# Eight-head attention: two heads in one pass of 48 f16 rows each, two query streams, masks in 64x64 blocks

**Profile.** How to read it: one execution, slowest core, us unless ns; L and a number is a source line. 1 busy time by engine, 2 the same in 40 slices (tenths; PEclk the granted TensorE clock), 3 DMA queues, 4 the chain that set the end, 5 groups by cost and what they waited for, 6 DMA issues and landing times.

```text
span 337.8 us, 4109 instructions; the slowest of 8 cores (333.9 to 337.8 us)
## 1 busy us (share of the span) xinstructions
PE 304.5 (90%) x1461; PEld 135.5 (40%) x1461; DVE 214.7 (64%) x449; ACT 155.1 (46%) x286; POOL 52.3 (15%) x32
## 2 busy tenths in 40 slices
PE   7698999969757499999999899999899999999995
PEld 2343444426411033323332333222464466644564
DVE  2854556367649848826884986432086877768762
ACT  1306334251700035576555655667314778246780
POOL 4106946098200000000000000000032000110000
PEclk9899999996967569999999999999999999999999
DMA  6988030300289500000000000000000000000000
GB/s 177 327 265 243 1 124 0 114 14 0 55 133 122 64 3 0 0 3 0 0 2 2 17 2 0 1 17 16 3 0 0 3 0 0 2 0 0 3 31 31
DMA packets 6099, 14.99 MB, mean 44 GB/s; under 512 B 1456, under 2 KB 1712, under 8 KB 6080
## 3 DMA queue, kind: packets, MB, share of 16 engines
q1 hardware_dynamic: 5984, 14.55, 17.8%
q0 software_dynamic: 96, 0.20, 0.2%
HBM read 10.63 MB, written 0.52 MB: 33 GB/s over the span
## 4 chain that ended last, share of the span: by engine, by line
PE 75%; DVE 10%; ACT 6%; issue 5%; DMA 2%; POOL 1%; SPq 0%; DVEq 0%; ACTq 0%
PE banks L1133 10%; PE banks L974 9%; PE banks L961 8%; PE banks L963 8%; PE banks L905 7%; PE banks L845 6%; PE banks L800 5%; PE banks L1040 3%; PE banks L834 3%; PE banks L1093 2%; PE banks L1043 2%; PE banks L855 2%; PE banks L857 2%; PE banks L856 2%; DVE xn L364 1%
## 5 line engine op out<-in xcount | busy, mean ns | idle before, releaser
L461 DVE CUSTOM_DVE_ANT_0 h_parts<-banks,noedge 128x1024 bf16<-128x1024 f32 x64 | 76.8, 1223 | 21.0 <-PE banks L905 18.6
L710 ACT ACTIVATE work<-banks 128x512 f32<-128x512 f32 x128 | 67.9, 601 | 46.7 <-PE banks L963 46.5
L905 PE MATMUL banks<-k_rows,q_rows 96*128 96x512 bf16 x128 | 43.2, 436 | 9.0 <-DMA k_rows<-kp 5.8
L961 PE MATMUL banks<-noedge_t,identb_s 128*128 128x512 bf16 x128 | 49.0, 383 | 1.1 <-ACT work L710 1.1
L963 PE MATMUL banks<-q_rows,k_rows 99*128 99x512 bf16 x128 | 48.8, 382 | 0.0
L280 POOL TENSOR_TENSOR rstd<-var,minus_half 128x4 f32<-128x4 f32 x8 | 8.1, 1017 | 201.9 <-DVE var L358 201.9
L294 POOL TENSOR_SCALAR noedge_t<-stage 128x1024 bf16<-128x1024 int32 x8 | 29.7, 3715 | 35.0 <-DMA stage<-in_adj_t 34.6
L1133 PE MATMUL banks<-wh,work 128*128 128x129 f32 x256 | 35.0, 285 | 0.0
L974 PE MATMUL banks<-work,vp 128*32 128x512 f32 x256 | 33.8, 605 | 0.0
L1133 PEld LDWEIGHTS banks<-wh,work 128*128 128x128 f32 x256 | 30.4, 191 | 5.3 <-issue 3.6
L565 DVE SCALAR_TENSOR_TENSOR work<-banks,fcol,work 128x512 f32<-128x512 f32 x32 | 23.2, 746 | 10.5 <-PE banks L1040 10.4
(11 more groups left out here) (146 smaller groups left out, 340.1 us busy)
## 6 DMA issues: line engine op xcount, KB each, us to landing
stage<-in_adj SPq DMA_DIRECT2D x8, 512.0 KB, 11.8
stage<-in_adj_t SPq DMA_DIRECT2D x8, 512.0 KB, 5.3
q_rows<-qp SPq DMA_DIRECT2D x6, 192.0 KB, 6.5
k_rows<-kp SPq DMA_DIRECT2D x6, 192.0 KB, 12.4
late_s<-in_late_pack SPq DMA_DIRECT2D x1, 898.0 KB, 15.6
gru_s<-in_gru_pack SPq DMA_DIRECT2D x1, 643.0 KB, 7.5
xs<-in_x SPq DMA_DIRECT2D x1, 512.0 KB, 4.8
out<-stage SPq DMA_DIRECT2D x2, 256.0 KB, 2.1
```

The lines of the kernel that those rows point to most:

```text
L461: v.tensor_tensor_reduce(junk[:, n % 2, :], two_banks(bank), noedge[:, t, :], 1.0, LOWEST, ALU.add, ALU.max, rowmax[:, hp, a * T + t:a * T ...
L710: a.activation(work[:, n % PROBS, :], psum[:, 4 + n % 3, :], ACT.Exp).then_inc(S["prob_ready"], 1)
L905: last = mm(psum[:, bank + h, :], q_rows[0:ROWS, 2 * hp + a, t * P:(t + 1) * P], k_rows[0:ROWS, 2 * hp + a, halves[h]], start=True, stop=True)
L961: mm(psum[:, 4 + n % 3, :], identb_s[:], noedge_t[:, kt, (j % 2) * HALF:(j % 2 + 1) * HALF], start=True, stop=False)
```

**Old kernel.**

| what | value |
|---|---|
| time, median of 3 runs | 340.43 us (339.5 to 340.62) |
| profiled execution, its own time | 339.73 us |
| its span on the slowest core | 337.8 us |
| TensorE busy over the span | 304.5 us (90%) |
| VectorE busy | 214.7 us (64%) |
| ScalarE busy | 155.1 us (46%) |
| GpSimd busy | 52.3 us (15%) |
| granted TensorE clock, mean of that core | 0.949 |

**Task.**

```python
h = jnp.maximum(_layernorm(x, axis=-1), 0.0)
...
q = (node_features @ Wq).reshape(b, n, h, d).transpose(0, 2, 1, 3)   # h = 8 heads, d = 16
...
scores = jnp.einsum('bhqd,bhkd->bhqk', q, k) / jnp.sqrt(jnp.float32(d))
scores = jnp.where(adjacency_matrix[:, None, :, :] > 0, scores, jnp.float32(-1000000000.0))
w = jax.nn.softmax(scores, axis=-1)
ctx = jnp.einsum('bhqk,bhkd->bhqd', w, v)
return ctx.transpose(0, 2, 1, 3).reshape(b, n, h * d) @ Wo + bo
```

**Patch.** Queries and keys are cut into two f16 parts, laid out as 48 rows for each head. The first head of a pair has its rows on partitions 0 to 47 and the second on 64 to 111. The first pair's rows are built on the chip's engines from projections whose columns are already repeated, without a DMA; the other pairs' rows still go by DMA. The scale of the scores is put into the exponential.

The queries go in two streams, one for each half of 512, the second four steps behind the first; a unit is one pair and one half, and the maxima are found for a unit at a time. In each step two mask products in quarters of 64x64 (straight for the first half, crossed for the second), row products of one head beside score products of the other, and then all value products of the step before follow each other. The equal weights of a lone node are added once for each unit through `vsum_rows` and `lone`.

```diff
-Q_BLOCKS = (0, 0, 1, 0, 2, 1)
-K_BLOCKS = (0, 1, 0, 2, 0, 1)
+Q_BLOCKS = (0, 0, 1)
+K_BLOCKS = (1, 0, 0)
 ROWS = HD * len(Q_BLOCKS)
...
+TOPS = 2
+GROUP = P // 2
...
+LAG = T // 2
+UNIT_STEPS = T * PAIRS + LAG
+AHEAD = 3
...
+        def row_uses(unit):
+            hp, half = divmod(unit, 2)
+            return [("row", unit, hp, half * TH + i, a) for i in range(TH) for a in range(2)]
...
+        lead_uses = row_uses(0) + [("max", 0)] + row_uses(1)[:AHEAD]
+        step_uses = row_uses(1)[AHEAD:]
+        for unit in range(2, UNITS):
+            rows = row_uses(unit)
+            step_uses += rows[:1] + [("max", unit - 1)] + rows[1:]
+        step_uses += [("max", UNITS - 1)] + [("sum", hp) for hp in range(PAIRS - 1)]
...
+        def streams(step):
+            at = [(half, *divmod(step - half * LAG, T)) for half in range(2)]
+            return [(half, hp, kt) for half, hp, kt in at if step >= half * LAG and hp < PAIRS]
+
+        jobs = [(step, half, hp, kt, a) for step in range(UNIT_STEPS) for a in (0, 1) for half, hp, kt in streams(step)]
...
+            for i, (keys, h, bank) in enumerate(FIRST_ROWS):
+                dve.wait_ge(S["first_hi_ready"], i + 1)
+                v.scalar_tensor_tensor(out=(q_rows, k_rows)[keys][:, 0, halves[h]], in0=first_hi[:, i, :], scalar=(qmask_s, kmask_s)[keys],
+                                       in1=psum[:, bank, :], op0=ALU.mult, op1=ALU.add).then_inc(S["rows0_ready"], 1)
...
+                a.activation(work[:, n % PROBS, :], psum[:, 4 + n % 3, :], ACT.Exp, scale=shrink[:]).then_inc(S["prob_ready"], 1)
...
+            def row_half(use, h):
...
+                _, unit, hp, t, a = use
+                rows = slice(a * GROUP, a * GROUP + ROWS)
+                return mm(psum[:, slot_bank(slot_at[use]) + h, :], q_rows[rows, hp, t * P:(t + 1) * P],
+                          k_rows[rows, hp, halves[h]], start=True, stop=True)
...
+            def mask(n):
...
+                for r in range(2):
+                    rows, cols = slice(r * GROUP, (r + 1) * GROUP), slice((r ^ half) * GROUP, ((r ^ half) + 1) * GROUP)
+                    edges = (noedge_t[rows, kt, halves[0]], crossed[rows, kt, :])[half]
+                    mm(psum[cols, 4 + n % 3, :], identb_s[rows, rows], edges, start=True, stop=False, skip_group_check=True)
+
+            def score(n):
...
+                _, half, hp, kt, a = jobs[n]
+                rows = slice(a * GROUP, a * GROUP + ROWS + TOPS)
+                mm(psum[:, 4 + n % 3, :], k_rows[rows, hp, kt * P:(kt + 1) * P], q_rows[rows, hp, halves[half]],
+                   start=False, stop=True, skip_group_check=True).then_inc(S["score_ready"], 1)
...
+            for step in range(UNIT_STEPS):
...
+                for turn in range(2):
...
+                    a = 1 - rows[0][4] if rows else turn
+                    now = [n for n in ns if jobs[n][4] == a]
...
+                    for n in now:
+                        mask(n)
                     if rows:
...
+                        slots_free(slot_at[rows[0]])
+                    for h in range(2):
+                        if rows:
+                            last = row_half(rows[0], h)
+                        if h < len(now):
+                            score(now[h])
+                    if rows:
+                        last.then_inc(S["slot_ready"], 1)
+                    if step and turn:
+                        context(step - 1)
```

More of the change, by code:

```diff
@@ L19 @@
 SLOT = 32
-Q_BLOCKS = (0, 0, 1, 0, 2, 1)
-K_BLOCKS = (0, 1, 0, 2, 0, 1)
+PARTS = 3
+Q_BLOCKS = (0, 0, 1)
+K_BLOCKS = (1, 0, 0)
 ROWS = HD * len(Q_BLOCKS)
-PARTS = 3
+TOPS = 2
+GROUP = P // 2
+REST = HD * 2 * (PAIRS - 1)
+TOP_UNIT = 64.0
+LOW_TOP = -float(2 ** 21)
+UNITS = 2 * PAIRS
+LAG = T // 2
+UNIT_STEPS = T * PAIRS + LAG
+AHEAD = 3
 SLOPE = 0.2
@@ L94, in build @@
         mask_s = sb("mask_s", [P, T])
+        ones_s = sb("ones_s", [P, P])
+        identh_s = sb("identh_s", [P, P], F16)
+        minus_ident = sb("minus_ident", [P, P], F16)
+        minus_lows = sb("minus_lows", [P, P], F16)
+        ones_b = sb("ones_b", [P, PARTS], BF16)
+        all_but_one = sb("all_but_one", [PARTS, 1])
+        lone = sb("lone", [PARTS, N], BF16)
+        top_units = sb("top_units", [TOPS, N], F16)
+        rowsq = sb("rowsq", [P, 2])
+        bound = sb("bound", [P, 2])
+        grow = sb("grow", [P, 2])
+        product = sb("product", [P, 1])
+        shrink = sb("shrink", [P, 1])
+        hsum = sb("hsum", [P, 2])
+        vsum = sb("vsum", [1, HEADS, HD])
+        vrest = sb("vrest", [1, HEADS, HD])
+        vparts = sb("vparts", [1, PARTS, HEADS, SLOT], BF16)
+        vsum_rows = sb("vsum_rows", [PARTS, HEADS, SLOT], BF16)
         edge01 = sb("edge01", [P, T, N], F16)
@@ L250, in contexts, with maxima_in @@
                 for j in range(4):
[L251 to L261, removed]
+                    row = (2 * hp + j % 2) * HD
+                    sp.dma_start(ctx_all[row:row + HD, halves[j // 2]], ctxn[SLOT * j:SLOT * j + HD, hp, :]).then_inc(S["ctx_in"], 16)
+            def maxima_in(unit):
+                hp, half = divmod(unit, 2)
+                sp.wait_ge(S["maxrow_ready"], unit + 1)
+                for a in range(2):
+                    row = a * GROUP + ROWS
+                    sp.dma_start(q_rows[row:row + TOPS, hp, halves[half]],
+                                 maxrow[a * TOPS * TH:(a + 1) * TOPS * TH, unit % 2, :]).then_inc(max_in[unit], 16)
+            for p in range(2):
+                for keys in range(2):
+                    rows_of(sp, keys, p)
+            maxima_in(0)
+            sp.wait_ge(S["vsum_cut"], PARTS + 1)
+            sp.dma_start(vsum_rows[:, :, :], vparts[:, :, :, :]).then_inc(S["vsum_in"], 16)
+            for unit in range(1, UNITS):
+                maxima_in(unit)
+            for hp in range(PAIRS - 1):
+                contexts(hp)
             for h in range(2):
@@ L509, in last_contexts, with cut_maxima @@
                 link(last)
[L511 to L519, removed]
+            def cut_maxima(unit):
+                hp, half = divmod(unit, 2)
+                tops = rowmax[:, hp, :].rearrange("p (a t) -> p a t", a=2)[:, :, half * TH:(half + 1) * TH]
+                rest = maxrest[:, unit % 2, :].rearrange("p (a t) -> p a t", a=2)
+                parts = maxpart[:, unit % 2, :].rearrange("p (a c t) -> p a c t", a=2, c=TOPS)
+                dve.wait_ge(S["slot_free"], slot_at[("row", unit, hp, half * TH + TH - 1, 1)] + 1)
+                link(v.tensor_scalar(rest, tops, LOW_TOP, None, ALU.max))
+                link(v.tensor_scalar(parts[:, :, 0, :], rest, 1.0 / TOP_UNIT, None, ALU.mult))
+                v.scalar_tensor_tensor(out=parts[:, :, 1, :], in0=parts[:, :, 0, :], scalar=-TOP_UNIT, in1=rest,
+                                       op0=ALU.mult, op1=ALU.add).then_inc(S["maxpart_ready"], 1)
             dve.wait_ge(noedge_t_ready, T)
             for use in slot_order[:-2]:
-                if use[0] == "max":
+                if use == ("max", 0):
+                    cut_maxima(0)
+                    dve.wait_ge(S["product_ready"], 1)
+                    v.reciprocal(shrink[:], product[:]).then_inc(S["shrink_ready"], 1)
+                empty(use)
+                if use[0] == "row" and use[1] >= 1 and use[3:] == ((use[1] % 2) * TH + TH - 1, 1):
                     cut_maxima(use[1])
-                empty(use)
-            dve.wait_ge(S["slot_free"], slot_at[("row", 0, T - 1, 1)] + 1)
+            dve.wait_ge(S["slot_free"], slot_at[("row", 1, 0, T - 1, 1)] + 1)
             v.tensor_scalar(alone_col[:], rowmax[:, 0, 0:T], NO_EDGE / 2, NO_EDGE, ALU.is_lt, ALU.mult
@@ new lines, in _, with part @@
+            turn_in(1)
+            def part(keys, h, p):
+                out = (qp, kp)[keys][0:REST, p, halves[h]]
+                act.wait_ge(S[("proj_ready", "rest_ready")[p]], 2 * keys + h + 1)
+                a.copy(out, psum[0:REST, rest_bank[keys][h], :]).then_inc(S[("part1_ready", "part2_ready")[p]], 1)
+            act.wait_ge(noedge_t_ready, T)
+            for i, (keys, h, bank) in enumerate(FIRST_ROWS):
+                act.wait_ge(S["first_ready"], i + 1)
+                if keys:
+                    a.activation(first_hi[:, i, :], psum[:, bank, :], ACT.Identity, bias=kunit_s).then_inc(S["first_hi_ready"], 1)
+                else:
+                    a.copy(first_hi[:, i, :], psum[:, bank, :]).then_inc(S["first_hi_ready"], 1)
@@ new lines, in _ @@
+            n = len(FIRST_ROWS)
+            act.wait_ge(S["first_ready"], n + 1)
+            a.copy(first_hi[:, n, :], psum[:, LATER_ROWS, :]).then_inc(S["first_hi_ready"], 1)
+            act.wait_ge(S["later_low"], 1)
+            a.copy(q_rows[:, 0, halves[1]], psum[:, LATER_ROWS, :]).then_inc(S["later_rows"], 1)
+            for keys in range(2):
+                for h in range(2):
+                    part(keys, h, 0)
+            for h in range(2):
```

(196 more changed lines are left out.)

276 lines of the change are left out of this document (112 added, 164 removed).

**After the run.** New time over old: 1.035, so slower.

The kernel takes 352.47 us instead of 340.52 us (medians of four executions). One execution of each kernel fell in a slower state of the chip (369.07 and 359.11 us), and the ratio is taken from runs outside it. It is 1.035, 95% interval 1.0322 to 1.0377: slower by 12 us, where 28 us less had been forecast. The profiled execution took 351.91 us; its cores spread from 339.0 to 350.4 us, while those of before lay within 333.9 to 337.8 us.

What follows compares the result with a forecast made beforehand. TensorE was taken to set the pace, with VectorE weighing as much after the change; steps of 102 instead of 119 us and scores 15 us earlier gave 32 us, less 4 kept back: 312 us, range 302 to 327.

Steps and rivals of the forecast that it cites:

- 17 us in the steps of the head attention: First mask to last saved context: 32 steps were to take some 102 us instead of 119.
- 15 us in what comes ahead of them: Before the first mask: rows without DMA, eight maxima instead of sixteen; scores start near 108 us, 15 us earlier.
- 4 us kept back: Taken off the 32 us gain for waits between short products.
- the full steps without maxima: Five full steps at ScalarE's 4 x 0.6 us with waits, 2.7 us each.
- about 2.8 us for TensorE: Each step: paired passes 1.3 us instead of 2.6, values 1.05, taken as 2.8 us with many more short weight loads.
- VectorE as the limit: 27 steps with maxima: two maxima at 1.22 us, read-out, cutting and transposition make about 3.0 us each, 81 us.
- ScalarE at 0.6 us for an exponential: Steps without maxima: four exponentials of 0.6 us with waits set 2.7 us a full step.
- The overlap by rows: Passes on separate array halves run together: masks two passes, scores and rows four, 1.3 us instead of 2.6.
- its rival (no overlap by rows, 357 us): Sixteen passes a step, 3.5 us plus 1.05 and a wait; 32 steps some 150 us; slower had chance 0.07.
- two passes less: Masks of a step in quarters: two passes instead of four, at 0.22 us a pass, 0.44 us less.
- The lead: Turning h to first mask: 12.4 and 26 us before; rows ready near 90 us, scores 15 us earlier.

Runs made afterwards that it cites:

- the last experiment: Changed kernel without row products and maxima of units 2 to 7, scores of steps 4 to 33 rotating over four banks; 340.96 us, ratio 1.0008.

**Why the prediction was wrong.**

Forecast were 312 us (302 to 327), faster, from two gains: 17 us in the steps of the head attention and 15 us in what comes ahead of them, less 4 us kept back. The time was 352.47 us against 340.52 us. By the traces, the 40 us between forecast and time are some 26 us in the steps even at full clock, 9 us of lower clock in them, and 9 us in what comes ahead of them, less the 4 us kept back.

- **Main cause of the slower time: the clock after a pause.** The last unit's maxima are transposed with no row product behind them, and TensorE stood still for 2.0 us. Soon after that its granted clock fell from 1.00 to 0.50 on every core, for some 3 us on three cores and some 24 us on the two slowest; a full step in this time took 5.35 us (value products at 221.03 and 226.38 us). With the pause filled by nine products that compute nothing, and nothing else changed, the clock held on that stretch and the kernel took 343.58 us: 8.9 of the 12 us. The prediction named no fall of the clock; it put the full steps without maxima at 2.7 us each. Neither side does it alone: with each mask as one product over the whole array, the same pause was followed by a fall on one core of eight, and without the later row products, which takes the pause away and uses the array still less, all cores kept 1.00. The kernel before has no such pause (its last maxima are transposed at 210.5 us right behind another product), and its clock stayed at 1.00 there.
- **Where the expected gain went: three score banks.** The prediction counted passes and busy engines, about 2.8 us for TensorE and 3.0 us for VectorE in a step, and had no wait for a free bank in its sum. The passes were sized rightly: where the scores could rotate over four banks, a step in which TensorE waits for nothing took 2.74 us. With three banks it takes 3.37 us, with row products or without them, because of each second turn's two masks one has to wait until the exponential of a score just made has left its bank. Once in four steps a unit's sums are saved as well, so that full steps take 3.6 us on average (14.45 to 14.59 us for four) against 3.0 forecast. From first mask to last sums it took 127.9 us even with the clock held, against 102 forecast and 119.1 before. With the later row products left out, a fourth bank shortened four steps from 14.25 to 12.42 us; over the 28 full steps that makes 13 us, an estimate, half of the missing 26. The rest, such as the saving of the sums and the first steps, was not taken apart by a run.
- **VectorE as the limit: wrong with three banks.** The row maxima were to weigh as much as TensorE. Leaving out 48 of the 64 shortened four steps from 14.59 to 14.25 us only. They fit almost whole into the shadow of the wait above; the chain does run through a row maximum once in four steps, but the way past it is nearly as long. Whether they would set the step with four banks is open, since no run had four banks and all the maxima.
- **ScalarE at 0.6 us for an exponential: mis-sized.** The scale as a column of the tile made it 684 ns. With the pause filled and a constant scale it took 595 ns, and the kernel took 340.69 instead of 343.58 us. Since a step passes through one exponential between score and mask, the 0.1 us counts in every full step.
- **The overlap by rows: right.** It was the open point of the forecast's sum, and its rival (no overlap by rows, 357 us) came near the measured time by accident. The trace shows four mask quarters starting within 0.01 us. But the pass is not all that is paid: from masks to scores lie 0.34 us where a pass is 0.22. The Trainium skill, page "TensorEngine Tiling (Array Packing)", section "Key Properties", says that a change of tiling mode drains the engine; the 0.12 us agree with it. Two traces side by side show the same: a score product of 99 rows starts 0.22 us after its whole mask in the kernel before (205.71 and 205.93 us), one of 50 rows 0.32 us after a whole mask in the kernel with whole masks (201.39 and 201.71 us). With whole masks the step grew by 0.19 us, where two passes less had been put at 0.44 us.
- **The lead: right in kind, half in size.** The first row product came 12.4 us after h was turned before and 7.6 us after; the forecast had some 6. The scores were to start near 108 us and started at 116.5: between the first maxima's transposition (104.4 us) and the first mask, TensorE works through three row pairs, both value projections, the sums and eight warming products, mostly at 1.2 GHz. Of the 15 us 6 came.

With the pause filled, the kernel is still 3 us behind the one before (3.9 us in the profiled executions): the 7 us of the lead are spent on steps that take 8.8 us more in all, and on 2 us around them.

**What to carry to other kernels.**

When a change halves the array time of a step, look for the loop that runs through another engine and back: count the buffers between product and reader, because here a step that makes two scores in each turn took 3.37 us with three banks and 2.74 us with four. Look also where a steady stream of products ends in a wait: here a pause of 2.0 us in a stage of thin products cost 8.9 us, and it shows only in the granted clock by core and stretch. Adding up busy times finds neither.

**What was unexpected of the hardware.**

- After the pause of 2.0 us the clock stayed at 1.2 GHz until 236 us on the slowest core although the records show TensorE busy for the whole of each stretch (4.00 of 4.00 us). It came back as two products over the whole array ended (2.08 us from 234.1 us); the same two at 215.5 us had not brought it back.
- A shorter wait, 0.96 us, came right before a fall on the slowest core of the last experiment, and passed without one on its fastest core. With masks over the whole array seven of eight cores went through the pause of 2.0 us at 1.00.
- Cores with the same program fell for different times, so one kernel's cores spread by 11 us (339.0 to 350.4) where they had spread by 4.
- Row products on the other half of the array's rows cost almost nothing: 3.38 us a step with them, 3.37 us without.
